# Attention output handled feature chunk by feature chunk, and one stack cleared by ScalarE

**Profile.** How to read it: one execution, slowest core, us unless ns; L and a number is a source line. 1 busy time by engine, 2 the same in 40 slices (tenths; PEclk the granted TensorE clock), 3 DMA queues, 4 the chain that set the end, 5 groups by cost and what they waited for, 6 DMA issues and landing times.

```text
span 245.6 us, 5372 instructions; the slowest of 8 cores (244.3 to 245.6 us)
## 1 busy us (share of the span) xinstructions
PE 238.4 (97%) x1840; PEld 164.5 (67%) x1840; DVE 198.2 (81%) x662; ACT 155.5 (63%) x319; POOL 123.0 (50%) x132
## 2 busy tenths in 40 slices
PE   5999999999999999999999999999999999997997
PEld 2488988877767566556977765768475576554754
DVE  7887989898689998978976989989889999820253
ACT  2584952644868586777846596777737879886020
POOL 5132126499969643795141343497522393676000
PEclk9999999999999999999999999999999999999999
DMA  6871939605970420129970123459813035024522
GB/s 134 251 170 43 237 97 216 155 8 126 226 169 5 130 50 1 46 58 223 206 137 1 28 68 91 129 120 207 161 27 111 5 91 141 3 54 126 110 75 88
DMA packets 18651, 26.57 MB, mean 108 GB/s; under 512 B 3648, under 2 KB 10432, under 8 KB 18624
## 3 DMA queue, kind: packets, MB, share of 16 engines
q1 hardware_dynamic: 18480, 26.22, 45.7%
q10 hardware_dynamic: 144, 0.01, 0.0%
HBM read 8.79 MB, written 2.36 MB: 45 GB/s over the span
## 4 chain that ended last, share of the span: by engine, by line
PE 71%; DVE 15%; POOL 4%; issue 3%; DMA 3%; ACT 2%; SPq 1%; DVEq 0%; POOLq 0%
PE ring_ps L592 19%; PE av_ps L676 13%; PE ring_ps L580 12%; PE ring_ps L660 10%; PE ring_ps L643 9%; DVE ring_ps L857 5%; PE av_ps L687 5%; DMA rec<-rscratch 3%; PE ring_ps L711 2%; DVE k_stack L434 1%; POOL rstd L967 1%; PE ring_ps L703 1%; ACT x_in L758 1%; DVE stats L895 1%; DVE mx L857 1%
## 5 line engine op out<-in xcount | busy, mean ns | idle before, releaser
L857 DVE CUSTOM_DVE_ANT_0 ring_ps<-ring_ps,causal 128x128 f32<-128x128 f32 (+3 forms) x256 | 117.7, 519 | 12.0 <-PE ring_ps L643 10.9
L643 PE MATMUL ring_ps<-k_stack,q_stack 62*128 62x256 f32 (+2 forms) x256 | 53.8, 355 | 0.2
L660 PE MATMUL ring_ps<-q_stack,k_stack 64*128 64x256 f32 (+2 forms) x256 | 52.2, 354 | 0.2 <-DVE mx L857 0.2
L660 PEld LDWEIGHTS ring_ps<-q_stack,k_stack 64*128 64x128 f32 x256 | 32.4, 185 | 15.9 <-issue 7.0
L643 PEld LDWEIGHTS ring_ps<-k_stack,q_stack 62*128 62x128 f32 x256 | 32.1, 185 | 13.0 <-DVE mx L857 5.0
L734 ACT ACTIVATE p_first<-ring_ps 128x512 f32<-128x512 f32 x64 | 34.3, 602 | 6.5 <-PE ring_ps L660 5.8
L857 DVE DVE_READ_ACCUMULATOR2_ANT mx<- 128x1 f32 x256 | 35.5, 139 | 0.0
L734 ACT ACTIVATE p_second<-ring_ps 128x384 f32<-128x384 f32 x64 | 27.9, 493 | 4.3 <-PE ring_ps L660 4.3
L387 POOL TENSOR_TENSOR rot<-tmp,trig_sb 128x512 f32<-128x512 f32 x11 | 15.0, 1363 | 21.1 <-ACT tmp L777 13.1
L974 POOL TENSOR_SCALAR_AFFINE_SELECT p_second<-p_second 128x512 f32<-128x512 f32 x16 | 10.4, 647 | 26.6 <-ACT p_second L734 26.6
L687 PE MATMUL av_ps<-causal 128*128 128x512 bf16 x76 | 20.7, 423 | 2.5 <-POOL xa_lo L955 2.5
(11 more groups left out here) (146 smaller groups left out, 594.9 us busy)
## 6 DMA issues: line engine op xcount, KB each, us to landing
q_stack<-parts_q SPq DMA_DIRECT2D x24, 256.0 KB, 4.1
k_stack<-parts_k SPq DMA_DIRECT2D x24, 256.0 KB, 5.7
x_in<-in_x SPq DMA_DIRECT2D x8, 256.0 KB, 3.5
y<-in_x SPq DMA_DIRECT2D x4, 512.0 KB, 4.6
num<-av_sb SPq DMA_DIRECT2D x32, 64.0 KB, 2.3
rec<-rscratch SPq DMA_DIRECT2D x4, 512.0 KB, 5.6
out_x<-y SPq DMA_DIRECT2D x8, 256.0 KB, 2.5
trig_sb<-in_trig SPq DMA_DIRECT2D x1, 512.0 KB, 7.9
```

The costliest lines, as they stand in the source:

```text
L643: last = nc.tensor.matmul(bank[:, 2 * P * a:2 * P * a + keys], q_stack[n % 2][rows, slot, P * qt:P * qt + P], k_stack[n % 2][rows, slot, 0 ...
L660: last = nc.tensor.matmul(exp_view(group, u)[:, h, :], k_stack[n % 2][rows, slot, P * kt:P * kt + P], q_stack[n % 2][rows, slot, q0:S], st ...
L857: last = nc.vector.tensor_tensor_reduce(out=bank[:, col:col + keys], in0=bank[:, col:col + keys], in1=causal[:, S - keys:S], scale=1.0, sc ...
```

**Starting point.**

| | before |
|---|---|
| time, median of 3 runs | 247.76 us (247.5 to 248.08) |
| time of the profiled execution | 247.18 us, span 245.6 us |
| TensorE busy | 238.4 us (97%), of that 20.7 us in 76 warm matmuls |
| VectorE busy | 198.2 us (81%) |
| ScalarE busy | 155.5 us (63%), its first normalization at 8.98 us after 6.41 us idle |
| GpSimd busy | 123.0 us (50%) |
| last copy of an attention group | 225.60 us |
| granted TensorE clock | 1.0 on all cores |

**Task.**

```python
xn = layernorm(x)                                   # x: (32, 512, 256)
Q, K, V = xn @ Wq.T + bq, xn @ Wk.T + bk, xn @ Wv.T + bv
Q, K = rope(Q), rope(K)                             # 16 heads of 16
w = softmax(where(causal, Q @ K.T / 4, -1e9))
attn = concat(w @ V) @ Wo.T + bo
ffn = sigmoid(xr @ W_r) * (square(relu(xk @ W_k)) @ W_v)   # xr, xk mix xn and xn of the token before
return x + attn + ffn
```

**Change tried.** Groups 0 and 1 of a sequence now fill feature chunk 0, groups 2 and 3 chunk 1 (before, groups 0 and 2 shared one chunk and 1 and 3 the other, and all four were needed for either). Sums, reciprocals, scratch, spreading read and semaphores are kept per chunk or per group: for each sequence four sum gathers in place of two, 16 numerator gathers in place of 8, two reciprocal instructions of 64 partitions in place of one of 128, four scratch writes and two spreading reads in place of two and one. The projection units go through the chunks one after the other: O0 and O1 hold chunk 0 for both token tiles, O0+ and O1+ chunk 1. ScalarE clears query stack 0 as a copy of a zero, VectorE clears query stack 1 as its first step. The position table is new as a whole, and so is the list of steps that VectorE takes over from GpSimd.

```diff
-    "recip": [590, 952, 1233, 1438],
-    "spread": [601, 954, 1250, 1440],
-    "spread_read": [634, 988, 1264, 1449],
...
-    "O0": [786, 1081, 1365, 1471],
-    "O0+": [788, 1084, 1369, 1473],
-    "O1": [761, 1074, 1359, 1474],
-    "O1+": [768, 1079, 1371, 1476],
...
-    "sum": [442, 572, 774, 906, 1114, 1212, 1397, 1433],
...
-    "normalize": [678, 703, 1035, 1046, 1321, 1337, 1460, 1462],
...
-    "blank_q": [21, 119],
-    "blank_k": [0, 259],
...
+    "recip": [491, 660, 794, 944, 1130, 1254, 1398, 1460],
+    "spread": [498, 667, 847, 970, 1133, 1263, 1414, 1462],
+    "spread_read": [539, 690, 863, 1023, 1160, 1289, 1441, 1470],
...
+    "O0": [793, 1091, 1376, 1483],
+    "O0+": [797, 1096, 1385, 1488],
+    "O1": [769, 1086, 1381, 1468],
+    "O1+": [775, 1093, 1387, 1491],
...
+    "sum": [404, 441, 533, 607, 688, 782, 890, 914, 1068, 1095, 1220, 1232, 1336, 1383, 1437, 1455],
...
+    "normalize": [589, 707, 929, 1058, 1207, 1338, 1457, 1482],
...
+    "blank_q": [1, 0],
+    "blank_k": [22, 275],
...
 HELPED = {
-    "blank_q": (0, 1),
+    "blank_q": (1,),
     "blank_k": (0,),
-    "center": (5, 6, 9, 10, 12, 13, 14),
-    "mul_QA": (1,),
-    "mul_QB": (0, 3),
+    "center": (6, 7, 9, 11, 13, 14),
+    "mul_QA": (0,),
+    "mul_QB": (0,),
...
-    "normalize": (0, 1, 3, 6, 7),
-    "rope_add_q": (0, 1, 3),
-    "rope_add_k": (),
-    "split_q_lo": (0, 1, 2, 3),
-    "split_k_lo": (0, 2),
-    "ksq_lo": (0, 2),
-    "y_gate": (1, 3),
-    "attn_lo": (0, 2, 3, 4, 5, 6, 7),
+    "normalize": (1, 3, 4, 7),
+    "rope_add_q": (0, 1),
+    "rope_add_k": (0,),
+    "split_q_lo": (0, 1),
+    "split_k_lo": (0, 1),
+    "ksq_lo": (0,),
+    "y_gate": (1,),
+    "attn_lo": (0, 2, 3, 6, 7),
 }
...
 def slots_of(g):
-    return 4 * (g % 2) + 2 * (g // 2)
+    return 2 * g
...
-        sums = sb("sums", [P, 64])
+        sums = [sb(f"sums{c}", [P // 2, 64]) for c in range(DC)]
...
-        rscratch = nc.dram_tensor("rscratch", (SLOTS, 2, 2 * S), F32, kind="Internal").ap()
+        rscratch = nc.dram_tensor("rscratch", (DC, 2, GH, 2, S), F32, kind="Internal").ap()
...
                 elif name == "num":
 
-                    n, q, half = k // 4, k // 2 % 2, k % 2
-                    sp.wait_ge(av_copied, NG * n + 2 * q + 2)
+                    n, g = divmod(k, NG)
+                    c, e = divmod(g, 2)
+                    sp.wait_ge(av_copied, k + 1)
...
-                    for j in (2 * half, 2 * half + 1):
-                        first, at = 64 * q + 16 * j, 32 * j
-                        sp.dma_start(num[first:first + 16, :, :].bitcast(F32), av_sb[at:at + 16, :, :]).then_inc(gathered, 16)
+                    for j in range(GH):
+                        first, at = 64 * e + 16 * j, 32 * j
+                        sp.dma_start(num[first:first + 16, c, :].bitcast(F32), av_sb[at:at + 16, e, :]).then_inc(gathered[g], 16)
...
-                    sp.dma_start(rec[:, :, :], rscratch.rearrange("h c e -> (h c) e").unsqueeze(1).to_broadcast(
-                        [2 * SLOTS, DK // 2, 2 * S])).then_inc(r_read, 16)
+
+                    n, c = divmod(k, DC)
+                    sp.wait_ge(r_written[c], 32 * (n + 1))
+                    if n:
+
+                        sp.wait_ge(attn_lo[c], n)
+                    sp.dma_start(rec[:, c, :], rscratch[c].rearrange("e j r t -> (e j r) t").unsqueeze(1).to_broadcast(
+                        [2 * SLOTS, DK // 2, S])).then_inc(r_read[c], 16)
...
+            def chunk_tokens(bank, hi_lo, w, a0, c, ready):
+
+                for half in range(2):
+                    for m, (i, j) in enumerate(TERMS):
+                        if j == 0:
+                            ready(i, c)
+                        at = P * (a0 + half)
+                        last = nc.tensor.matmul(bank[:, D * half:D * half + D], hi_lo[i][:, c, at:at + P], weights[w][j][:, c, :],
+                                                start=c == 0 and half == 0 and m == 0,
+                                                stop=c == 1 and half == 1 and m == 2)
+                return last
...
+                elif name in ("O0", "O1"):
+                    last = chunk_tokens(bank, (num, at_lo), "o", 2 * int(name[1]), half, ready)
...
+                if name == "blank_q":
+                    if k == 0:
+                        act.wait_ge(blank, 3)
+                    nc.scalar.activation(q_stack[k][:, :, :].rearrange("p h t -> p (h t)"), zero[:, :].to_broadcast([P, SLOTS * S]),
+                                         ACT.Copy).then_inc(blank_q[k], 1)
```

More of the change, by code:

```diff
@@ L72 @@
[L72 to L86, removed]
@@ L109 @@
[L109 to L118, removed]
@@ L119 @@
-    "max": [178, 179, 181, 183, 184, 185, 188, 198, 199, 201, 202, 203, 216, 217, 218, 243, 244, 248, 256, 261,
[9 rows of a table removed]
-    "turn": [186, 189, 191, 192, 194, 195, 196, 204, 208, 210, 212, 215, 230, 235, 237, 249, 253, 260, 266, 269,
[10 rows of a table removed]
-    "high": [222, 307, 378, 443, 513, 585, 679, 763, 843, 930, 1001, 1105, 1153, 1229, 1294, 1358],
-    "low": [223, 308, 383, 445, 517, 588, 695, 765, 846, 931, 1005, 1109, 1157, 1232, 1298, 1362],
-    "exp_pe": [242, 245, 247, 257, 262, 265, 279, 280, 284, 294, 295, 327, 328, 331, 333, 342, 344, 347, 357, 358,
[9 rows of a table removed]
@@ L190 @@
-    "mul_KA": [102, 182, 558, 923],
-    "read_KB": [93, 171, 581, 937],
-    "mul_KB": [108, 213, 586, 948],
-    "warm": [4, 6, 9, 13, 17, 20, 23, 26, 28, 30, 32, 33, 36, 41, 239, 252, 1439, 1442, 1443, 1446, 1448, 1450,
-        1451, 1452, 1454, 1456, 1457, 1458, 1459, 1461, 1463, 1465, 1468, 1469, 1478, 1480, 1481, 1483],
+    "aggr": [19, 81, 140, 511],
+    "rstd": [23, 83, 150, 537],
+    "T0": [36, 97, 223, 691],
+    "T1": [37, 99, 213, 689],
+    "rope_add_q": [71, 163, 390, 834],
+    "rope_add_k": [114, 239, 631, 996],
@@ new lines @@
+    "split_q": [75, 167, 464, 855],
+    "split_q_lo": [93, 180, 486, 900],
+    "split_k": [119, 261, 650, 1021],
+    "split_k_lo": [124, 267, 661, 1032],
+    "read_V0": [108, 179, 622, 976],
+    "read_V1": [102, 176, 695, 926],
+    "read_K0": [96, 204, 512, 877],
+    "read_K1": [105, 158, 664, 1140],
+    "square": [111, 209, 698, 1268],
+    "ksq_hi": [131, 268, 720, 1274],
+    "ksq_lo": [153, 308, 853, 1380],
+    "read_R0": [185, 278, 711, 1464],
+    "read_R1": [138, 244, 734, 1284],
@@ new lines @@
+    "read_F0": [221, 473, 1050, 1471],
+    "read_F1": [177, 376, 1045, 1469],
+    "load_y": [152, 181, 1062, 1341],
+    "y_bias": [199, 438, 1125, 1450],
+    "y_gate": [226, 509, 1253, 1475],
+    "recip": [491, 660, 794, 944, 1130, 1254, 1398, 1460],
+    "spread": [498, 667, 847, 970, 1133, 1263, 1414, 1462],
+    "spread_read": [539, 690, 863, 1023, 1160, 1289, 1441, 1470],
+    "read_O0": [803, 1100, 1389, 1490],
+    "read_O1": [783, 1097, 1393, 1494],
+    "QA": [50, 112, 313, 790],
+    "QA+": [58, 123, 317, 792],
@@ new lines @@
+    "QB": [44, 110, 304, 751],
+    "QB+": [63, 141, 309, 753],
+    "KA": [60, 121, 396, 851],
+    "KA+": [70, 157, 399, 856],
+    "KB": [53, 151, 577, 936],
+    "KB+": [55, 164, 580, 941],
+    "V0": [69, 136, 610, 957],
+    "V0+": [92, 146, 614, 963],
+    "V1": [72, 143, 684, 915],
+    "V1+": [95, 169, 687, 920],
+    "K0": [73, 194, 499, 858],
+    "K0+": [79, 197, 508, 864],
+    "K1": [65, 116, 645, 1127],
+    "K1+": [84, 154, 652, 1132],
+    "R0": [161, 265, 694, 1454],
+    "R0+": [175, 270, 702, 1461],
@@ new lines @@
+    "R1": [101, 228, 718, 1271],
+    "R1+": [126, 236, 724, 1277],
+    "F0": [210, 462, 1034, 1452],
+    "F0+": [215, 466, 1043, 1459],
+    "F1": [165, 368, 1029, 1433],
+    "F1+": [172, 371, 1039, 1436],
+    "O0": [793, 1091, 1376, 1483],
+    "O0+": [797, 1096, 1385, 1488],
+    "O1": [769, 1086, 1381, 1468],
+    "O1+": [775, 1093, 1387, 1491],
+    "stats": [13, 15, 16, 18, 74, 76, 77, 78, 122, 132, 135, 137, 312, 363, 370, 496],
+    "center": [25, 26, 28, 30, 87, 90, 86, 91, 160, 156, 173, 166, 544, 648, 653, 655],
@@ new lines @@
+    "load_x": [0, 0, 41, 49, 103, 109, 235, 316],
+    "sum": [404, 441, 533, 607, 688, 782, 890, 914, 1068, 1095, 1220, 1232, 1336, 1383, 1437, 1455],
+    "num": [463, 506, 562, 617, 804, 827, 868, 988, 1102, 1136, 1195, 1272, 1395, 1422, 1446, 1456],
+    "normalize": [589, 707, 929, 1058, 1207, 1338, 1457, 1482],
+    "attn_hi": [611, 741, 1035, 1067, 1345, 1365, 1466, 1484],
+    "attn_lo": [723, 750, 1075, 1079, 1361, 1373, 1467, 1487],
+    "store": [956, 966, 1216, 1281, 1473, 1476, 1492, 1497],
@@ new lines @@
+    "hi_T0": [38, 100, 230, 703],
+    "low_T0": [43, 104, 240, 705],
+    "hi_T1": [45, 118, 233, 692],
+    "low_T1": [51, 120, 237, 696],
+    "load_q": [80, 82, 113, 115, 130, 134, 171, 174, 178, 238, 241, 319, 548, 552, 612, 640, 646, 678, 897, 901,
+        917, 921, 961, 980],
+    "load_k": [125, 127, 139, 142, 144, 149, 323, 329, 336, 339, 397, 401, 656, 659, 693, 697, 706, 710, 1033,
+        1037, 1042, 1044, 1049, 1057],
```

(127 more changed lines are left out.)

36 lines of the change are left out of this document (removed), and 88 rows, old and new, of the table AT.

**Forecast.** The prediction took the dependent chain at the end and VectorE's work at the start as deciding: 2.4 us plus 0.9 us gained, 0.5 us lost for later issues, so 2.8 us off 247.76, about 245.0 us, range 242.8 to 247.5.

**Effect.** Run time went up by 3.4%.

| | before | after |
|---|---|---|
| time, median | 247.92 us (4 runs, 247.5 to 272.44) | 255.74 us (4 runs, 254.93 to 258.26) |
| ratio of after to before | | 1.0339, 95% interval 1.0249 to 1.0429 |
| profiled execution, span of its slowest core | 247.18 us, 245.6 us | 258.26 us, 256.3 us |
| spans of the eight cores | 244.3 to 245.6 us | 250.9 to 256.3 us |
| first scores start, slowest core | 47.28 us | 54.84 us |

The kernel became 3.4% slower, where 1.1% faster was forecast.

What follows compares the result with a forecast made beforehand.

Steps and rivals of the forecast that it cites:

- Between them TensorE is nearly always busy ... so I expect nothing there in itself: Between start and end: TensorE nearly always busy, its useful matmuls unchanged, so no change in time expected there.
- The start: 0.9 us from ScalarE's clear: Start: ScalarE clears one stack while waiting, sparing VectorE a memset with 1.86 us on the chain; 0.9 us counted.
- The end: 2.4 us less: Behind the last attention group: shorter spreading read, 1.0 us, and fewer projection matmuls, about 1.4 us; 2.4 us gained.
- the way from the reciprocals to the product: End: the spreading read moves 256 KB for the last chunk instead of 512 KB, estimated at 1.0 us less.
- the halved work behind it: End: with chunk 0 done beforehand only 12 of 24 projection matmuls are left, about 1.4 us less.
- The doubled issues: 0.5 us lost: SyncE's one queue: gathers, sums, writes and reads double; 0.5 us lost for stack loads and maxima rows issued later.
- The strongest way to the other side: Score stage waits for maxima rows 0.25 us in each of 16 groups, 4 us; about 248.9 us; slower given 0.12.

**Why the prediction was wrong.**

**The main cause.** The prediction took the start for a gain of 0.9 us, from the clear of one stack on ScalarE, and put the new order of the other steps there at nothing. That step failed: the start became 5.4 us longer in the median over the cores, and 7.6 us between the two slowest. The new order of steps let ScalarE split off the high part of the query weights before the first normalization (its position went from 31 to 21). VectorE's low part of these weights (`wq_lo`), which reads two inputs from SBUF, then stood ready behind a 3.47 us memset, and from that moment GpSimd's tiny product for the normalization (`shift`) could not run: it took 3.68 us in place of 0.20, TensorE idled for 3.5 us and then worked for some 5 us at a granted clock of 0.50 (1.2 GHz). With this one split moved back behind the normalization, the changed kernel took 251.49 us in place of 255.74; with the same split moved forward in the old kernel, that one took 253.03 and 255.63 us where it had taken 248.12, and on the two of its cores where the weights came too late for the wait the span stayed at 245.6 and 245.4 us. So it is shown in both directions that this one move costs most of what was lost: 4.2 of the 7.8 us in the median. What stands behind it, that the low part holds GpSimd because both read SBUF, is a reading: no run gave the low part other inputs.

The Trainium skill, "SBUF — State Buffer", section "Who interferes with whom", states that VectorE and GpSimd share one pair of SBUF ports as an exclusive lock, that a VectorE instruction with two SBUF inputs contends with a GpSimd instruction that reads SBUF, and that issue order decides who blocks. By that rule the trace agrees on who stands against whom: `wq_lo` has two SBUF inputs and `shift` reads SBUF. It differs on the moment: `shift` was held from 8.47 us on, while `wq_lo` is recorded from 11.47 to 12.10 us. This fits a lock that counts from when the instruction is ready in the queue, not from when it starts. In the old kernel with the split moved forward, where the high part was ready by 8.30 us, `shift`, due at 8.74, was held; where it was ready at 8.79 or later, `shift` took 0.20 us.

**"Between them TensorE is nearly always busy ... so I expect nothing there in itself."** This is said of the attention stage, and it failed too. The attention stage took 3.3 us longer in the median over the cores. Two normalization steps on VectorE ran beside back-to-back work of GpSimd and took 1.78 and 1.99 us in place of 0.41; TensorE idled 1.5 us on every core, and on five of eight its granted clock fell behind that, to 0.57 on average over 4 us on the slowest. Where the clock did not fall the stage took 180.0 to 180.2 us, so the idle time made up about two of the three us and the clock about one. With the early split moved back and the two steps on ScalarE that idle time and the dip went, and the stage took 178.0 us, where it had taken 181.1 with the split alone moved back and 177.7 in the kernel before. The whole kernel took 248.44 to 251.32 us, a spread too wide to show the 3 us in the time itself. The same section of the Trainium skill names `tensor_scalar`, the operation of these steps, among those that can contend by using both ports, where their operands allow it, and says the second to issue blocks until the first is done. The trace agrees for the second step, which ended 0.15 us behind the GpSimd instruction that had started before it (125.71 and 125.56 us). It goes further for the first step: that one started at 121.54 beside a GpSimd instruction that ended at 122.00, and yet it lasted to 123.32, behind two more GpSimd instructions, the last of which ended at 123.18.

**The start: 0.9 us from ScalarE's clear.** The clear itself went as described: 3.62 us in idle time, and a memset of VectorE fell away. But no gain shows. With the early split moved back, so that GpSimd was held no more, the first scores started at 47.4 us in the median over the cores, and at 47.3 before; TensorE waited up to 1.9 us for the load of a stack ahead of them. No run moved the clear alone, so what it gave by itself stays open.

**The end: 2.4 us less.** Direction right, size wrong: 0.9 us in the median, 0.8 us between the slowest cores. On these two, the way from the reciprocals to the product became 0.9 us shorter where 1.0 was counted, and the halved work behind it 1.0 us shorter where 1.4 was. Missing in the sum was SyncE's queue at this very place. It issued the last sums 1.31 us after the copy, where it had been 0.03, and the writes 0.78 us after the reciprocals, also against 0.03, since gathers of about 0.6 us each stood ahead. The reciprocals so ended 3.70 us after the copy, not 2.65, and that lost 1.05 us. The spreading read gave more than was counted: from its issue to the product 3.35 us in place of 4.84, but it was issued 0.6 us later behind the reciprocals.

**The doubled issues: 0.5 us lost.** Too small, and in another place. With half as many gathers, and the early split moved back, the stretch from the last copy to the end was 17.8 us on every core, against 18.8 in the median with all gathers and 19.5 in the kernel before; with the two steps on ScalarE as well it was 17.8 against 19.1. That is 1.1 to 1.4 us, and more was hidden: VectorE's last product was then held by a GpSimd sum and took 1.62 to 2.00 us in place of 0.69. Without that hold the stretch would be about 17.8 - 1.1 = 16.7 us, by my estimate from these durations, which is 2.8 us less than before: the gain of 2.4 us would have been there. In the attention stage the runs show no cost of the issues: 178.0 us with all gathers and 177.9 us with half. The wait for a stack load, which the same term names, did occur, up to 2.5 us on the slowest core; but no gather had been issued by then, so it comes from the new order.

**The strongest way to the other side** was named as maxima rows that reach the scores late in each of 16 groups. That did not occur: on the slowest core the only load that TensorE waited for in that stage was the one of a stack, ahead of its first scores. The loss came mainly from two single places, both between VectorE and GpSimd, and TensorE's lower clock made each larger. The order of the whole schedule was rightly named as the risk, but without its mechanism, and all that is slower had a chance of 0.12.

**What to carry to other kernels.**

When steps are put in a new order, list for each short GpSimd step on the critical chain what VectorE has ready at that time: a two-input instruction queued behind a long one can hold GpSimd for the rest of the long one, as it did here for 3.68 us. Look at durations, not only at waits, for such a wait appears in the profile as a longer instruction (3.68 us in place of 0.20) and not as idle time of its engine. When one wait is taken out, look whether the step it frees runs into the next: with fewer gathers the last product came earlier and was held by GpSimd. Price a stop of TensorE above its length where the clock falls after it, and at the end of a kernel count the DMA issues that stand between the last result and the next dependent issue.

**What the runs showed of the hardware.**

- With a VectorE instruction of two SBUF inputs ready behind it, GpSimd was held for the rest of a 3.47 us memset and for the 0.63 us of that instruction. In the run with the split moved forward the line between held and free lay between 8.30 and 8.79 us for the end of the split, with `shift` starting at 8.74. The memset alone held nothing: beside it `shift` took 0.20 us.
- VectorE was held in turn: a product of two SBUF inputs took 0.69 us alone, and up to 2.00 us beside a GpSimd sum of 2.35 us. On all sixteen cores of the two profiles with half the gathers it ended 0.54 to 0.56 us behind that sum.
- The cores of one execution can fall on different sides of such a line by when their DMAs land: spans of 245.4 and 251.5 us stood beside each other at the same work.
- After 3.5 us without matmuls TensorE's granted clock was 0.50 for about 5 us; after 1.5 us without, it was 0.57 on average over the 4 us that began about 2 us later. The shorter stop does not always have this effect: the clock fell behind it on five of eight cores of the changed kernel and on six of eight with the split moved back, and stayed at 1.00 on the others.
